# A macaron block on one Trainium2 core: normed blocks transposed by DMA as float16 halves instead of on TensorE in float32

## What was changed

Except for the first segment, which keeps the old way, the normed block is split while its tokens are still in the partitions. ACT copies `xn_tok` to the high half, float16, in `half_tok` (now L619, for attention L631), and DVE subtracts it from `xn_tok` for the low half beside it (L814, L830). Both halves lie in one row of 1024 elements of a partition. SP then issues one transposing DMA (L377, L384) from `half_tok` to the tile `xn` (or `xa`) that holds both halves with features in the partitions: 128 partitions by 1024 float16 elements, 256 KB, as eight pieces of 128 by 128. The first gate and the first projection wait for that DMA's semaphore. The four transposes on PE and their turn of the bank are gone. `xn` has two places instead of three, `xn_tok` two instead of four, and the next block's norm waits for the low half of the one before. In the planner the high half gets slot t + 4 behind the four norm operations of slots t to t + 3, the low half slot t + 5 or the next with room, and the transfer the slot after it.

```diff
--- before.py
+++ after.py
@@ -107,7 +107,7 @@
 
-    def layer_norm(t, i, of, transpose, hi, lo):
+    def layer_norm(t, i, of):
         t = vector(t, of + "stats", i, SPARE)
...
@@ -115,10 +115,11 @@
             act_at[t + j].append((of + "norm", TT * i + j))
-        normed[of] = t + TT
-        t = take(t + TT + 1, transpose, i, lo)
-        act_at[t + 1].append((hi, i))
-        return t
+        act_at[t + TT].append((of + "hi", i))
+        t = vector(t + TT + 1, of + "lo", i, T + 64)
+        sp_at[t].append((of + "T", i))
+        normed[of] = t
+        return t + 1
 
...
@@ -274,12 +275,15 @@
         h_hi, h_lo = sb("h_hi", [P, NH, T], F16), sb("h_lo", [P, NH, T], F16)
-        NX = 3
-        xn_hi, xn_lo = sb("xn_hi", [P, NX, T], F16), sb("xn_lo", [P, NX, T], F16)
         down_sb = sb("down_sb", [P, T])
 
-        xn_tok = sb("xn_tok", [P, 4, T])
-        xa_hi, xa_lo = sb("xa_hi", [P, BB, T], F16), sb("xa_lo", [P, BB, T], F16)
+        NX = 2
+        xn, xa = sb("xn", [P, NX, 2, T], F16), sb("xa", [P, BB, 2, T], F16)
+        xn_hi, xn_lo, xa_hi, xa_lo = xn[:, :, 0, :], xn[:, :, 1, :], xa[:, :, 0, :], xa[:, :, 1, :]
+
+
+        xn_tok = sb("xn_tok", [P, 2, T])
+        half_tok = sb("half_tok", [P, 4, 2, T], F16)
         stats = sb("stats", [P, 4, TT, 6])
...
@@ -366,7 +370,21 @@
                 for kind, i in sp_at[n]:
-                    if kind == "store_k":
+                    if kind == "T":
+                        sp.wait_ge(sem("lo"), i + 1)
+                        if i >= NX:
+                            sp.wait_ge(sem("up"), NC * (i - NX + 1))
+                        sp.dma_start_transpose(xn[:, i % NX, :, :].rearrange("p h (t q) -> p (h t) q", q=P),
+                                               half_tok[:, i % 2, :, :].rearrange("p h n -> p (h n)")
+                                               ).then_inc(sem(f"xn_T{i % NX}"), 16)
+                    elif kind == "att_T":
+                        sp.wait_ge(sem("att_lo"), i + 1)
+                        if i >= BB:
+                            sp.wait_ge(sem("proj_v"), i - BB + 1)
+                        sp.dma_start_transpose(xa[:, i % BB, :, :].rearrange("p h (t q) -> p (h t) q", q=P),
+                                               half_tok[:, 2 + i % 2, :, :].rearrange("p h n -> p (h n)")
+                                               ).then_inc(sem(f"xa_T{i % BB}"), 16)
+                    elif kind == "store_k":
                         sp.wait_ge(sem("phi_k"), BB * (i + 1))
...
@@ -423,18 +441,19 @@
 
-            def norm_T(s):
-                pe.wait_ge(sem("norm"), TT * (s + 1))
-                take_turn("norm_T", s)
+            def norm_T():
+                pe.wait_ge(sem("norm"), TT)
                 for t in range(TT):
-                    made = pe.transpose(misc_ps[:, cols(t, P)], xn_tok[:, s % 2, cols(t, P)], ident[:, :])
+                    made = pe.transpose(misc_ps[:, cols(t, P)], xn_tok[:, 0, cols(t, P)], ident[:, :])
                 made.then_inc(sem("norm_T"), 1)
...
                 i, bank = s % NX, gate_ps[n % NG]
-                if c == 0:
-                    pe.wait_ge(sem("xn_lo"), s + 1)
+                if n == 0:
+                    pe.wait_ge(sem("lo"), 1)
+                elif c == 0:
+                    pe.wait_ge(sem(f"xn_T{i}"), 16 * ((s - 1) // NX + 1 if i else s // NX))
                 if s == 0 and c % SL == 0:
...
@@ -488,22 +507,14 @@
                 for kind, i in pe_at[n]:
-                    if kind == "norm_T":
-                        norm_T(i)
-                    elif kind == "out_T":
+                    if kind == "out_T":
                         pe.wait_ge(sem("down_evac"), i + 1)
...
                         made.then_inc(sem("out_T"), 1)
-                    elif kind == "att_T":
-                        pe.wait_ge(sem("att_norm"), TT * (i + 1))
-                        take_turn(kind, i)
-                        for t in range(TT):
-                            made = pe.transpose(misc_ps[:, cols(t, P)], xn_tok[:, 2 + i % 2, cols(t, P)], ident[:, :])
-                        made.then_inc(sem("att_T"), 1)
                     elif kind == "proj_k":
-                        pe.wait_ge(sem("xa_lo"), i + 1)
+                        pe.wait_ge(sem(f"xa_T{i % BB}"), 16 * (i // BB + 1))
                         pe.wait_ge(sem("watt_lo"), 2)
...
@@ -542,14 +553,8 @@
             def norm(blk, t, k, out):
-                act.activation(xn_tok[:, k, cols(t, P)], x_tok[:, blk * TT + t, :], ACT.Identity,
+                act.activation(xn_tok[:, k // 2, cols(t, P)], x_tok[:, blk * TT + t, :], ACT.Identity,
                                bias=shift[:, k, t:t + 1], scale=rstd[:, k, t:t + 1]).then_inc(sem(out), 1)
-
-            def xn_high(s):
-                act.wait_ge(sem("norm_T"), s + 1)
-                if s >= NX:
-                    act.wait_ge(sem("up"), NC * (s - NX + 1))
-                act.activation(xn_hi[:, s % NX, :], misc_ps[:, :], ACT.Copy).then_inc(sem("xn_hi"), 1)
 
...
@@ -602,19 +608,27 @@
                         k, t = divmod(i, TT)
-                        act.wait_ge(sem("shift"), k + 1)
+                        if t == 0:
+                            act.wait_ge(sem("shift"), k + 1)
+                            act.wait_ge(sem("lo"), k)
                         norm(segs[k][1], t, k % 2, "norm")
-                    elif kind == "xn_hi":
-                        xn_high(i)
+                    elif kind == "hi":
+                        act.wait_ge(sem("norm"), TT * (i + 1))
+                        if i >= 3:
+                            act.wait_ge(sem(f"xn_T{i % NX}"), 16 * ((i - 3) // NX + 1 if i % NX else (i - 2) // NX))
+                        act.activation(half_tok[:, i % 2, 0, :], xn_tok[:, 0, :], ACT.Copy).then_inc(sem("hi"), 1)
                     elif kind == "att_norm":
                         a, t = divmod(i, TT)
-                        act.wait_ge(sem("att_shift"), a + 1)
+                        if t == 0:
+                            act.wait_ge(sem("att_shift"), a + 1)
+                            if a:
+                                act.wait_ge(sem("att_lo"), a)
                         norm(a, t, 2 + a % 2, "att_norm")
-                    elif kind == "xa_hi":
-                        act.wait_ge(sem("att_T"), i + 1)
+                    elif kind == "att_hi":
+                        act.wait_ge(sem("att_norm"), TT * (i + 1))
                         if i >= BB:
-                            act.wait_ge(sem("proj_v"), i - BB + 1)
-                        act.activation(xa_hi[:, i % BB, :], misc_ps[:, :], ACT.Copy).then_inc(sem("xa_hi"), 1)
+                            act.wait_ge(sem(f"xa_T{i % BB}"), 16 * (i // BB))
+                        act.activation(half_tok[:, 2 + i % 2, 0, :], xn_tok[:, 1, :], ACT.Copy).then_inc(sem("att_hi"), 1)
                     elif kind == "k_evac":
...
@@ -799,8 +809,10 @@
                         norm_shift(i % 2, "rstd", i + 1, "shift")
-                    elif kind == "xn_lo":
-                        xn_low(i)
+                    elif kind == "lo":
+                        dve.wait_ge(sem("hi"), i + 1)
+                        dve.tensor_tensor(half_tok[:, i % 2, 1, :], xn_tok[:, 0, :], half_tok[:, i % 2, 0, :], ALU.subtract
+                                          ).then_inc(sem("lo"), 1)
                     elif kind == "resid":
...
@@ -813,10 +825,10 @@
                         norm_shift(2 + i % 2, "att_rstd", i + 1, "att_shift")
-                    elif kind == "xa_lo":
-                        dve.wait_ge(sem("xa_hi"), i + 1)
-                        dve.tensor_tensor(xa_lo[:, i % BB, :], misc_ps[:, :], xa_hi[:, i % BB, :], ALU.subtract
-                                          ).then_inc(sem("xa_lo"), 1)
+                    elif kind == "att_lo":
+                        dve.wait_ge(sem("att_hi"), i + 1)
+                        dve.tensor_tensor(half_tok[:, 2 + i % 2, 1, :], xn_tok[:, 1, :], half_tok[:, 2 + i % 2, 0, :],
+                                          ALU.subtract).then_inc(sem("att_lo"), 1)
                     elif kind == "phi_k":
```

More of the change, by code:

```diff
@@ L133, in macaron_program @@
         if s:
-            layer_norm(NC * s - NORM_LEAD, s, "", "norm_T", "xn_hi", "xn_lo")
+            layer_norm(NC * s - NORM_LEAD, s, "")
         t = take(NC * (s + 1) + LAG + 1, "out_T", s, "resid")
@@ L151, in att_head @@
         for j, a in enumerate(blocks_of(b)):
-            t = layer_norm(max(at + 4 * j, t - 8), a, "att_", "att_T", "xa_hi", "xa_lo")
+            t = layer_norm(max(at + 4 * j, t - 8), a, "att_")
             gpsimd(t, "x_bias", a, 1)
@@ L238, in macaron_program @@
         down_in[max(later[n + LAG], max(down_in, default=0))].append(n)
-    consumer = {"norm_T": "xn_lo", "out_T": "resid", "att_T": "xa_lo", "proj_k": "k_evac", "proj_q": "q_evac",
+    consumer = {"norm_T": "lo", "out_T": "resid", "proj_k": "k_evac", "proj_q": "q_evac",
```

(12 more changed lines are left out.)

## What the kernel has to compute

```python
def ffn(x):                       # x: tokens x 128; 8 experts, Wg and Wu 128 x 512, Wd 512 x 128
    acc = 0
    for wg, wu, wd in experts:
        acc = acc + (silu(x @ wg) * (x @ wu)) @ wd
    return acc

x = x + 0.5 * ffn(layernorm(x))
x = x + linear_attention(layernorm(x))   # 16 heads of 8 features, running sums over the 1024 tokens
x = x + 0.5 * ffn(layernorm(x))          # the same weights again
```

## Where the time went without the edit

| | |
|---|---|
| median of 3 runs | 2141.38 us (2140.99 to 2141.46) |
| the profiled execution | 2141.31 us, of which its span is 2139.6 us |
| PE busy | 2104.5 us, 98% of the span |
| DVE busy | 1790.3 us, 84% |
| ACT busy | 1419.5 us, 66% |
| POOL busy | 405.9 us, 19% |
| DMA | 98.19 MB, mean 46 GB/s |

### Its profile

The page is one execution under the profiler, slowest core; times in us unless marked ns, Lnnn a source line. Parts: engine busy times, 40 slices in busy tenths (PEclk is TensorE's granted clock), DMA queues, the critical chain, the costliest instruction groups (busy, mean ns, idle before and its releaser), DMA issues.

```text
span 2139.6 us, 29759 instructions
## 1 busy us (share of the span) xinstructions
PE 2104.5 (98%) x9856; PEld 967.2 (45%) x9856; DVE 1790.3 (84%) x3030; ACT 1419.5 (66%) x2481; POOL 405.9 (19%) x331
## 2 busy tenths in 40 slices
PE   6999999999999999999999999999999999999999
PEld 2444444444444444444444444444444444444444
DVE  8877788888988888888798889888988888897776
ACT  5767766766677666766765776677667766665665
POOL 0001022221222132112311322121312231230000
PEclk9999999999999999999999999999999999999999
DMA  7000131022201220212021123022112212300000
GB/s 203 1 1 1 55 88 50 1 60 60 53 25 40 70 68 21 64 32 77 11 79 31 29 63 81 5 70 70 30 28 76 73 40 51 84 25 6 6 5 6
DMA packets 48554, 98.19 MB, mean 46 GB/s; under 512 B 3600, under 2 KB 26768, under 8 KB 48400
## 3 DMA queue, kind: packets, MB, share of 16 engines
q1 hardware_dynamic: 48400, 96.29, 17.0%
HBM read 82.64 MB, written 13.63 MB: 45 GB/s over the span
## 4 chain that ended last, share of the span: by engine, by line
PE 90%; DVE 5%; ACT 3%; issue 2%; DMA 0%; POOL 0%; ACTq 0%; DVEq 0%
PE bank L453 10%; PE bank L442 10%; PE bank L444 9%; PE bank L443 9%; PE bank L466 9%; PE bank L467 9%; PE bank L465 9%; PE bank L454 9%; PE bank L455 9%; DVE bank L734 2%; DVE h_lo L739 1%; PE bank L521 1%; DVE arena L845 1%; ACT silu_sb L563 1%; PE bank L528 1%
## 5 line engine op out<-in xcount | busy, mean ns | idle before, releaser
L563 ACT ACTIVATE silu_sb<-bank,scal 128x512 f32<-128x512 f32 x1024 | 703.5, 687 | 658.3 <-PE bank L444 654.8
L734 DVE SCALAR_TENSOR_TENSOR bank<-silu_sb,scal,bank 128x512 f32<-128x512 f32 x1024 | 769.7, 752 | 324.6 <-ACT silu_sb L563 320.7
L739 DVE TENSOR_TENSOR h_lo<-bank,h_hi 128x512 f16<-128x512 f32 x1024 | 695.9, 680 | 0.1
L569 ACT ACTIVATE h_hi<-bank 128x512 f16<-128x512 f32 x1024 | 604.1, 590 | 8.0 <-DVE bank L734 7.6
L453 PE MATMUL bank<-xn_hi,wu_hi 128*128 128x512 f16 x1024 | 389.5, 380 | 13.7 <-DVE h_lo L739 10.4
L442 PE MATMUL bank<-xn_hi,wg_hi 128*128 128x512 f16 x1024 | 389.2, 380 | 3.0 <-DVE wg_lo L728 3.0
L443 PE MATMUL bank<-xn_lo,wg_hi 128*128 128x512 f16 x1024 | 389.1, 380 | 0.0
L444 PE MATMUL bank<-xn_hi,wg_lo 128*128 128x512 f16 x1024 | 389.1, 380 | 0.0
L454 PE MATMUL bank<-xn_lo,wu_hi 128*128 128x512 f16 x1024 | 388.9, 380 | 0.0
L455 PE MATMUL bank<-xn_hi,wu_lo 128*128 128x512 f16 x1024 | 388.9, 380 | 0.0
L465 PE MATMUL bank<-h_hi,wd_lo 128*128 128x512 f16 x1024 | 388.1, 379 | 0.0
(11 more groups left out here) (117 smaller groups left out, 1268.5 us busy)
## 6 DMA issues: line engine op xcount, KB each, us to landing
arena<-rep_scratch SPq DMA_DIRECT2D x128, 512.0 KB, 6.9
rep_scratch<-arena SPq DMA_DIRECT2D x16, 512.0 KB, 2.8
x_tok<-in_L_attn_x SPq DMA_DIRECT2D x16, 256.0 KB, 5.4
arena<-den_scratch SPq DMA_DIRECT2D x8, 512.0 KB, 4.6
out<-x_tok SPq DMA_DIRECT2D x16, 256.0 KB, 2.3
arena<-in_L_ffn_Wg SPq DMA_DIRECT2D x4, 512.0 KB, 5.6
arena<-in_L_ffn_Wu SPq DMA_DIRECT2D x4, 512.0 KB, 9.0
arena<-in_L_ffn_Wd SPq DMA_DIRECT2D x4, 512.0 KB, 10.1
```

Of the source, the lines that this page charges most:

```text
L563: act.activation(silu_sb[:, n % 3, :], gate_ps[n % NG][:, :], ACT.Silu, scale=unscale[G]).then_inc(sem("silu"), 1)
L569: act.activation(h_hi[:, n % NH, :], up_ps[n % NUP][:, :], ACT.Copy).then_inc(sem("h_hi"), 1)
L734: dve.scalar_tensor_tensor(up_ps[n % NUP][:, :], silu_sb[:, n % 3, :], h_scale, up_ps[n % NUP][:, :], ALU.mult, ALU.mult).then_inc(sem("h" ...
L739: dve.tensor_tensor(h_lo[:, n % NH, :], up_ps[n % NUP][:, :], h_hi[:, n % NH, :], ALU.subtract).then_inc(sem("h_lo"), 1)
```

## Expected

The prediction took PE's queue, busy 98% of the span, to bound the kernel. 2141.3 - 20.7 for the batches + 2 for meetings with POOL = 2122.6, so 2123 us; forecast 2117 to 2128 (0.68), wider range 2117 to 2135 (0.84).

## Measured

New time over old: 0.9905, so faster.

The changed kernel takes 2121.06 us (2120.29 to 2121.55, median of 4 runs) against 2141.35 (2140.99 to 2141.46): a ratio of 0.9905, 95% interval 0.9888 to 0.9922. It is faster by 20.3 us. The profiled execution's span is 2119.8 us, 19.8 less.

What follows compares the result with a forecast made beforehand.

Steps and rivals of the forecast that it cites:

- The batches: On PE, 47 of 48 batches of four transposes go, at 0.44 us each: 20.7 us off the path.
- ACT's high half: On ACT, the copy now read from SBUF takes 720 ns against 598; 5.6 us in all, nothing on the path.
- The kinder order: High half on ACT a slot ahead of DVE's low half, earlier at the exponentials: 0 to 3 us gain, taken 0.
- rival 1: DVE sets the pace once PE is quicker; batches return as h_lo waits, gain 0 to 4 us, 2137 to 2141; chance 0.06.
- Meetings with POOL: DVE's low halves with two SBUF inputs contend with POOL: 13 share slots, 8 x 0.25 = 2 us taken, 0 to 10 possible.
- The landing: Transposing DMA bounded by 2.3 and 13.7 us, hidden by 16.2 us lead; segment 1 has 4.8; cost taken 0.
- Rival 4: Transfers land in some 10 us and only segment 1's first gate waits, 1.6 to 8.9 us: 2124 to 2132; chance 0.1.
- Rival 2: Transfers land late, PE waits at first gates and projections; decides from 16.4 us on, 2216 at 18 us; chance 0.06.
- SP's order: On SP, copies queue behind transfers, shortest distance falls from 5 slots to 4, POOL up to 1 us late; taken 0, at most 3.
- POOL's wait for copies: Sign on POOL: the wait stays under 20 us if the forecast is right; more than 60 would show copies held behind transfers.
- Rival 3: Copies held behind transfers on SP delay POOL and DVE's scans; ten rounds at 3 us each give 2153; chance 0.04.
- PE's wait for `h_lo`: Sign on PE: its wait for DVE's low half of h stays at 10 to 14 us; 30 would show DVE setting the pace.

Runs made afterwards that it cites:

- e6_one_of_four: The kernel before with one PE transpose in place of four in 47 of 48 batches, leaving out three quarters of each normed block; 2126.19 us, ratio 0.9929.
- e9_hi_first: The changed kernel with ACT's high half moved back to the slot of DVE's low half, at the front of ACT's list; 2124.64 us, ratio 0.9923.
- e10_again_hi_first: e1_pe_again with ACT's high half moved back to the slot of DVE's low half, at the front of ACT's list; 2140.12 us, ratio 0.9995.
- e1_pe_again: The changed kernel with four transposes of the identity, read by nobody, put back on PE for each of the 47 blocks; 2138.51 us, ratio 0.9987.
- e2_lead10: The changed kernel with the norm chain started 10 slots ahead of the first gate instead of 18, from segment 2 on; 2211.64 us, ratio 1.0331.
- e5_early12: The changed kernel with copies of k and q listed in SP's order 12 slots ahead of their product instead of 6; 2121.15 us, ratio 0.9906.
- e7_hi_with_lo: The changed kernel with ACT's high half moved to the end of ACT's list for the low half's slot, in eight places behind the exponentials; 2146.14 us.

## Afterwards

### Why the prediction was right

Forecast 2123, measured 2121.1, inside the forecast's own range. The size of the main term was right. The small terms were wrong one by one and nearly offset each other; that the sum came within 2 us is in that part luck.

- **The batches, 20.7 us.** Right. PE's busy time fell by 21.5 us, 0.11 us per transpose cost its full price in e6_one_of_four, and the clock row stayed at 9.
- **ACT's high half.** Forecast 720 ns at worst and off the path. It took 631 (median of L619); ACT still idles 637.5 us behind PE.
- **The kinder order, 0 to 3 us, taken 0.** This is a step that failed: 3.6 us in the changed kernel (e9_hi_first), 1.6 with the batches on PE (e10_again_hi_first). The place was named (the high half ahead of the exponentials), and the price was a little above the bounds. A gain at a place where PE is seen waiting should not have been taken at nothing.
- **What DVE had while PE transposed.** Missing from the prediction, except as rival 1, which had it as nearly the whole gain. Against e1_pe_again and e10_again_hi_first, 3.2 and 5.1 us of the 20.6 came back as stalls; in the order of the kernel before, by e6_one_of_four, nothing did. So how much of this lies between the two kernels of the change is not shown. What is shown is the net with the order's gain, +0.6 us in the stall sum (17.7 to 18.3), against the +2 that the forecast had for another reason.
- **Meetings with POOL, taken 2 us.** Too much as a separate term. The low halves, DVE's line for segments and for attention (ns shortest, median, longest):

```profile
L814 DVE TENSOR_TENSOR half_tok<-xn_tok,half_tok x31: 679/684/1537, 82.7 to 2032.4; 128x512 f16<-128x512 f32 x31
...
L830 DVE TENSOR_TENSOR half_tok<-xn_tok,half_tok x16: 677/684/1214, 187.8 to 1610.5; 128x512 f16<-128x512 f32 x16
```

Eight of the 47 took 1.13 to 1.54 us (by the slots 13 were counted), 4.5 us of DVE's time in all: the size per meeting was as forecast. The longest, on DVE, POOL and then PE:

```profile
1448.75 1.54 DVE L814 TENSOR_TENSOR half_tok<-xn_tok,half_tok 128x512 f16<-128x512 f32 x1
...
1447.24 2.49 POOL L952 TENSOR_TENSOR arena<-arena 128x512 f32<-128x512 f32 x2
...
1450.94 0.39 PE L472 MATMUL bank<-xn,wu_hi 128*128 128x512 f16 x1 [0.27 <-DVE h_lo L748]
```

It is the only one of the eight that a wait of PE follows, and that is 0.27 us; behind the other seven the starts from gate to up keep their usual 0.22 us. The Trainium skill's rule ("SBUF — State Buffer", Who interferes with whom), that two SBUF inputs on VectorE contend with GpSimd's reads, agrees with the 684 ns and the 1.54 us here; what it says nothing of is whether anyone waits for the lost time, and that decided.

- **The landing, bounded by 2.3 and 13.7, taken near 2.3.** 3.1 us, and 4.8 at most in segments. Segment 1's lead is 4.8 us as worked out, and nothing is paid. Rival 4 falls. So does the sum by the Trainium skill's figure for it ("VectorE: DVE Perf Modes", The three transpose paths): 1309 ns for a block would make an estimated 10.5 us for the eight one after another, and the trace has 3.1 for all eight. Rival 2's mechanism exists, as e2_lead10 shows, but needs a lead of 3 us where the kernel has 16.
- **SP's order, taken 0.** The time was right, the sign to look for was not: POOL's wait for copies should have stayed under 20 us, and is 53.2. The longest, on POOL, with SP's rows:

```profile
931.08 2.50 POOL L952 TENSOR_TENSOR arena<-arena 128x512 f32<-128x512 f32 x2 [22.01 <-DMA arena<-rep_scratch]
...
923.02 1.27 SPq L377 DMA_TRANSPOSE xn<-half_tok  x1
924.39 0.54 SPq L399 DMA_DIRECT2D arena<-rep_scratch  x1
```

The copy goes out right behind the transfer that waited for its low half, and POOL begins when it has landed, 6.7 us later. Rival 3's mechanism is there. But POOL has time (it is 19% busy), and the scan stands slots behind. Idle time of POOL was the wrong gauge; e5_early12 takes it away and gains nothing.
- **PE's wait for `h_lo`, 10 to 14 us.** 11.1.

### What to carry to other kernels

Where one engine is busy for 98% of the time, count what leaves its queue at the distance from start to start, and then ask whether another engine used that time to catch up. That depends on the place: here nothing came back as waits in one order (e6_one_of_four), and 3 to 5 of 20.6 us in another (e1_pe_again, e10_again_hi_first). Look at the places where that engine is seen waiting, and at what stands directly ahead of the cause on the other engine; an operation of 0.6 us was worth 0.5 us a head on one side of the exponentials and cost 3 us on the other. A wait that grows on an idle engine (POOL's 53 us) says nothing until the wait behind it on the critical engine has been looked at.

### What the hardware showed that I had not expected

- Eight transposed blocks of 128 by 128 in float16, SBUF to SBUF, land 3.1 us after issue in one DMA (256 KB), and four in 2.5 (128 KB). The issue holds SP 1.25 us either way, against 0.53 for a plain copy of 512 KB.
- The transfers doubled the packets: 98185 in all, 53232 of them under 512 bytes. The broadcast copies land in 7.1 us (median) where they took 6.9. A transfer that was issued right behind two of them in e2_lead10 took 6.5 us.
- After 6.3 idle microseconds PE came back at 1.2 GHz for some 3 us. Waits of 2.4 to 2.9 us went with 3.4 us at that clock in four of the eight heads of e7_hi_with_lo, and in the other four by none.
